# Own tokens and queries behind the last key/value group, and key sums on GpSimd

### What does this kernel compute?

```python
x = x + einsum('bct,bcd->bdt', x, L0_weights[cond])          # x: (128, 32, 256); a 32x32 mixing matrix for each sequence
# attention with a paged cache: k and v of ALL tokens are written, then each row reads the table of its own blocks
q, k, v = x @ Wq.T, x @ Wk.T, x @ Wv.T                       # 8 query heads, 4 key heads, 32 wide
q = rope(rms(q, q_scale), pos); k = rope(rms(k, k_scale), pos)   # pos = kv_lens[b] + t
k_blocks[blk, :, off, :] = k; v_blocks[blk, :, off, :] = v   # blk = pos // 16, off = pos % 16
scores = (q @ k_blocks[block_tables].T) / 16                 # window of 128 positions
x = x + (softmax(scores) @ v_blocks[block_tables]) @ Wo.T
x = x + x @ W.T + scaling * (x @ A[adapter].T) @ B[adapter].T    # low rank 16
x = x + einsum('bct,bcd->bdt', x, L3_weights[subject]) + bias[subject]
```

### Which lines change?

- Group 0 is mixed after projection 2 (before: 1), the lookup of the blocks comes at step 2 (before: 3), and within a step the mixing now comes ahead of it. ScalarE takes roots, misses and distances of a group one step after its squares, behind the copy of the next projection.
- Own tokens follow the last mixing, the queries follow `tail_weights(0)`, and `wq`, `x_own` and the late weights are loaded later. The side product moves from bank 5 to bank 1.
- GpSimd adds the two rotated key parts of groups 1 to 6 after every third cache gather, and it makes the rotation tables of tiles 8 to 31. It no longer waits for a match before a cache gather.
- The first 16 chunks are matched four to a group.

```diff
-MIX_AT = [1, 4, 6, 8, 10, 12, 14, 16]
-MATCH_GROUP = [1 + (c - 1) // 3 if c else 1 for c in range(NCH)]
+MIX_AT = [2, 4, 6, 8, 10, 12, 14, 16]
+MATCH_GROUP = [1 + c // 4 if c < 16 else 5 + (c - 16) // 3 for c in range(NCH)]
...
-        LOOKUP_AT, X1_AT = 3, 12
+        LOOKUP_AT = 2
+        POOL_SUMS = range(1, 7)
...
             load_x(0)
             sp.dma_start(own_ints[:, :], a["own_ints"]).then_inc(S["own_ints_in"], 16)
-            sp.wait_ge(xt_in[0], 16)
             load_x(1)
...
+            sp.wait_ge(xt_in[0], 16)
             load_x(2)
             sp.dma_start(grid[:, :], a["grid"]).then_inc(S["grid_in"], 16)
-            sp.wait_ge(xt_in[1], 16)
-            for r in range(3, XT_RING + 1):
-                load_x(r)
-            sp.dma_start(late[:, LATE["wq"]], a["late"][:, LATE["wq"]]).then_inc(S["wq_in"], 16)
-            sp.dma_start(x_own[:, :, :], a["x_own"]).then_inc(S["x_own_in"], 16)
...
+            for r in range(3, XT_RING + 5):
                 load_x(r)
             for n in range(GROUPS):
                 store_kv(n)
...
                 if n == 1:
                     sp.wait_ge(S["own_eye"], 1)
                     sp.dma_start(mats.rearrange("(k b) e -> b k e", k=2), own_mat_rows[:, :, :]).then_inc(S["own_out"], 16)
+                    sp.dma_start(late[:, LATE["wq"]], a["late"][:, LATE["wq"]]).then_inc(S["wq_in"], 16)
+                    sp.dma_start(x_own[:, :, :], a["x_own"]).then_inc(S["x_own_in"], 16)
...
+                    sp.dma_start(late[:, LATE["wq"].stop:], a["late"][:, LATE["wq"].stop:]).then_inc(S["late_in"], 16)
...
+            for part, at in ((0, slice(1, 3)), (1, slice(0, 4, 3))):
+                if part == 0:
+                    pool.wait_ge(S["sines_done"], 2)
+                    pool.wait_ge(S["gains_ready"], 4)
+                g.tensor_tensor(quarters[:, EARLY:TILES, at, :], sines[:, part, EARLY:TILES, None, :].broadcast_to([P, TILES - EARLY, 2, HALF]),
+                                k_gain[:, part, None, :, :].broadcast_to([P, TILES - EARLY, 2, HALF]), op=ALU.mult).then_inc(S["late_tables_ready"], 1)
...
             for c in range(NCH):
-                if c >= 2:
-                    pool.wait_ge(S["met_done"], c - 1)
                 gather(kv_g[:, c, :], cache_rows, orig_idx[:, c:c + 1], CACHE * BLK, S["orig_in"])
...
+                if c % 3 == 2 and 1 + c // 3 in POOL_SUMS:
+                    n = 1 + c // 3
+                    pool.wait_ge(S["k_turned"], n + 1)
+                    pool.wait_ge(S["k_summed"], n)
+                    if n >= 2:
+                        pool.wait_ge(S["k_scaled"], n - 1)
+                    parts = k_parts[:, n % 2, :].rearrange("p (h j f) -> p h j f", j=2, f=HALF)
+                    g.tensor_tensor(k_sum[:, n % 2, :].rearrange("p (h f) -> p h f", f=HALF), parts[:, :, 0, :], parts[:, :, 1, :],
+                                    op=ALU.add).then_inc(S["k_summed"], 1)
...
                 if s < ROUNDS:
                     project(s)
-                if 0 <= s - X1_AT - 1 < 2:
-                    pe.wait_ge(S["x1_moved"], DC)
-                    project_queries(s - X1_AT - 1)
+                if s in MIX_AT:
+                    mix(group_at(s))
                 if s == LOOKUP_AT:
...
             tail_weights(0)
+            pe.wait_ge(S["side_ready"], 1)
+            mm(bank[1][:, 0:OT], side_l[:, :], sel[0:OWN, SEL["side_i"]], start=True, stop=True).then_inc(S["side_done"], 1)
+            pe.wait_ge(S["x1_moved"], DC)
+            project_queries(0)
+            project_queries(1)
+            pe.wait_ge(S["bias_ready"], 1)
             tail_weights(1)
...
-            for s in range(ROUNDS + 1):
+            for s in range(ROUNDS + 2):
                 if s < ROUNDS:
                     move_y(s)
...
+                if s in MIX_AT:
+                    move_kv(group_at(s))
...
+                if s - 1 in MIX_AT:
+
+                    n = group_at(s - 1)
                     roots(n)
...
-                if s == X1_AT:
-                    for c in range(DC):
-                        act.wait_ge(S["x1_done"], c + 1)
-                        s_.activation(x1T[:, c, :], bank[6 + c][:, :], ACT.Copy).then_inc(S["x1_moved"], 1)
-                if 0 <= s - X1_AT - 1 < 2:
-                    square_queries(s - X1_AT - 1)
+            for c in range(DC):
+                act.wait_ge(S["x1_done"], c + 1)
+                s_.activation(x1T[:, c, :], bank[6 + c][:, :], ACT.Copy).then_inc(S["x1_moved"], 1)
```

More of the change, by code:

```diff
@@ L277, in build @@
             r_col_ready side_ready w_bc_done w_bc_moved blk_done side_done blk_ready w_key_ready bias_ready miss_done met_done
-            orig_ready orig_in late_orig_in new_idx_ready angles_ready sines_done tables_ready gains_ready
+            orig_ready orig_in late_orig_in new_idx_ready angles_ready sines_done tables_ready late_tables_ready gains_ready
             mid_ready warmed pen_sq pen_ready y_done y_moved l0_done kv_moved sq_done ms_done root_done kv_step k_turned k_summed k_scaled paced
@@ L380, in _, with pause @@
             gather(side_rows[:, :], a["side"], own_ints[:, 1:2], NSUB, S["side_gath"])
+            for part, at in ((0, slice(1, 3)), (1, slice(0, 4, 3))):
[4 more added lines that the diff above has]
+                                k_gain[:, part, None, :, :].broadcast_to([P, TILES - EARLY, 2, HALF]), op=ALU.mult).then_inc(S["late_tables_ready"], 1)
+            pauses = [0]
+            def pause():
+                if pauses[0]:
+                    pool.wait_ge(S["paced"], pauses[0])
+                g.memset(idle_area[:, :], 0.0).then_inc(S["paced"], 1)
+                pauses[0] += 1
             pool.wait_ge(S["orig_ready"], 1)
@@ L384, in _ @@
             for c in range(NCH):
-                if c >= 2:
-                    pool.wait_ge(S["met_done"], c - 1)
                 gather(kv_g[:, c, :], cache_rows, orig_idx[:, c:c + 1], CACHE * BLK, S["orig_in"])
[L388 to L393, removed]
-            for c in range(DC):
-                g.tensor_tensor(tail[:, c, P * c:P * c + P], tail[:, c, P * c:P * c + P], ident, op=ALU.add).then_inc(S["w2_eye"], 1)
+                if c == NCH - 6:
+                    pool.wait_ge(S["side_gath"], 16)
+                    pool.wait_ge(S["sel_in"], 16)
+                    g.tensor_tensor(side_l[:, :].rearrange("b (j t) -> b j t", j=BPT), sel[0:OWN, SEL["side_p"]].rearrange("b (j t) -> b j t", j=BPT),
+                                    side_rows[:, None, :].broadcast_to([OWN, BPT, T]), op=ALU.mult).then_inc(S["side_ready"], 1)
+                if c >= NCH - 3 and c < NCH - 1:
+                    if c == NCH - 3:
+                        pool.wait_ge(S["late_in"], 16)
+                        pool.wait_ge(S["more_const_in"], 16)
+                    half = c - (NCH - 3)
+                    g.tensor_tensor(tail[:, half, P * half:P * half + P], tail[:, half, P * half:P * half + P], ident,
+                                    op=ALU.add).then_inc(S["w2_eye"], 1)
+                if c % 3 == 2 and 1 + c // 3 in POOL_SUMS:
[7 more added lines that the diff above has]
+                                    op=ALU.add).then_inc(S["k_summed"], 1)
             pool.wait_ge(S["orig_in"], 16 * NCH)
@@ L403, in _ @@
                 if c < NCH - 1:
-                    if c:
-                        pool.wait_ge(S["paced"], c)
-                    g.memset(idle_area[:, :], 0.0).then_inc(S["paced"], 1)
+                    pause()
         @block.tensor
@@ L480, in _ @@
                     last.then_inc(S["blk_done"], 1)
-                if s in MIX_AT:
-                    mix(group_at(s))
-                if s == X1_AT:
[L485 to L493, removed]
+            pe.wait_ge(S["x_own_in"], 16)
+            pe.wait_ge(S["own_in"], 16 * BPT)
+            pe.wait_ge(S["blk_ready"], 1)
+            pe.wait_ge(S["w_bc_moved"], 2)
+            for c in range(DC):
+                for i in range(OT):
+                    last = mm(bank[6 + c][:, own_tile(i)], x_own[:, i, P * c:P * c + P], bd[:, i, :],
+                              start=True, stop=True)
+                last.then_inc(S["x1_done"], 1)
             def tail_weights(h):
@@ L523, in _ @@
             pe.wait_ge(S["k_turned"], GROUPS)
-            pe.wait_ge(S["side_ready"], 1)
-            mm(bank[5][:, 0:OT], side_l[:, :], sel[0:OWN, SEL["side_i"]], start=True, stop=True).then_inc(S["side_done"], 1)
             for q in range(3):
                 own_x3(q)
-            pe.wait_ge(S["bias_ready"], 1)
             turn_queries(0)
@@ L758, in turn_keys_in_parts @@
                 if 4 * n == EARLY:
-                    dve.wait_ge(S["tables_ready"], 4)
+                    dve.wait_ge(S["late_tables_ready"], 2)
                 if n >= 2:
@@ L768, in sum_keys @@
             def sum_keys(n):
+                if n in POOL_SUMS:
+                    return
+                if n:
+                    dve.wait_ge(S["k_summed"], n)
```

(39 more changed lines are left out.)

### What did one profiled run look like?

One profiled execution on the slowest core, in us unless ns is written; L12 is line 12 of the kernel. 1 busy time (PEld: TensorE's weight loads), 2 busy tenths in 40 slices (PEclk: granted clock), 3 DMA queues, 4 the chain that ended last, 5 costly groups with the idle time before them and its releaser, 6 DMA issues. The chain is left out here.

```text
span 136.7 us, 3035 instructions; the slowest of 8 cores (126.8 to 136.7 us)
## 1 busy us (share of the span) xinstructions
PE 104.7 (77%) x1040; PEld 73.1 (53%) x1040; DVE 87.8 (64%) x292; ACT 76.8 (56%) x204; POOL 67.6 (49%) x93
## 2 busy tenths in 40 slices
PE   6385799929977978199733994867797689999992
PEld 6273478704755747177412573534454466676770
DVE  3888098079769682900569469669669487867640
ACT  3008585482858553911742159949778744867502
POOL 6577002627454572530056069999999999200000
PEclk9999999995999999959995599999999999999999
DMA  0778999999979778180036401111101211300102
GB/s 11 196 193 210 232 334 251 358 352 260 197 216 240 181 135 227 42 218 17 0 60 211 153 9 50 28 39 34 34 16 41 56 52 42 88 0 0 43 0 77
DMA packets 12129, 16.75 MB, mean 123 GB/s; under 512 B 3204, under 2 KB 8297, under 8 KB 12115
## 3 DMA queue, kind: packets, MB, share of 16 engines
q1 hardware_dynamic: 9235, 11.16, 27.6%
q0 software_dynamic: 2448, 5.01, 16.6%
q10 hardware_dynamic: 432, 0.41, 1.1%
HBM read 13.14 MB, written 4.85 MB: 132 GB/s over the span
## 5 line engine op out<-in xcount | busy, mean ns | idle before, releaser
L360 POOL DMA_INDIRECT kv_area<-in_cache,orig_idx x22 | 22.8, 1036 | 36.5 <-DVE winner L746 19.4
L419 PE MATMUL psum<-first,xt_area 128*128 128x256 f32 x128 | 33.6, 416 | 4.3 <-DMA first<-in_first 2.6
L419 PEld LDWEIGHTS psum<-first,xt_area 128*128 128x128 f32 x128 | 25.8, 209 | 11.8 <-DMA first<-in_first 2.9
L360 POOL DMA_INDIRECT kv_area<-new_rows,new_idx x22 | 22.7, 1031 | 9.2 <-DMA new_rows<-kv_o 5.8
L780 DVE TENSOR_REDUCE ssum<-sq 128x16 f32<-128x512 f32 x8 | 5.5, 686 | 22.8 <-ACT sq L964 21.7
L1095 ACT ACTIVATE xt_area<-xt_area,neg_max 128x176 f32<-128x176 f32 x32 | 13.8, 432 | 8.9 <-DVE neg_max L882 6.2
L434 PE MATMUL psum<-y_area,turned 32*32 32x256 f32 x256 | 9.6, 411 | 8.4 <-issue 4.7
L964 ACT ACTIVATE sq<-psum 128x512 f32<-128x512 f32 x8 | 4.8, 597 | 16.7 <-remote 8.6
L957 ACT ACTIVATE y_area<-psum 128x512 f32<-128x512 f32 x16 | 8.9, 581 | 9.3 <-issue 7.2
L894 DVE TENSOR_SCALAR normed<-xt_area,p_inv 128x176 f32<-128x176 f32 x32 | 12.7, 438 | 0.6
L882 DVE CUSTOM_DVE_ANT_0 xt_area<-psum,pen_area 128x176 f32<-128x176 f32 x32 | 9.6, 336 | 2.9 <-PE psum L563 2.8
(11 more groups left out here) (125 smaller groups left out, 182.5 us busy)
## 6 DMA issues: line engine op xcount, KB each, us to landing
xt_area<-in_xT SPq DMA_DIRECT2D x16, 256.0 KB
new_rows<-kv_o SPq DMA_DIRECT2D x8, 512.0 KB, 3.8
late<-in_late SPq DMA_DIRECT2D x1, 768.0 KB
x_own<-in_x_own SPq DMA_DIRECT2D x1, 512.0 KB
out<-y_area SPq DMA_DIRECT2D x4, 128.0 KB, 1.7
kv_area<-in_cache,orig_idx POOLq DMA_INDIRECT x22
kv_area<-new_rows,new_idx POOLq DMA_INDIRECT x22, 2.7
first<-in_first ACTq DMA_DIRECT2D x1, 256.0 KB
```

Source lines behind the costliest of these rows:

```text
L360: g.indirect_dma_start(dst, None, src, bass.IndirectOffsetOnAxis(ap=idx, axis=0), bounds_check=rows - 1, oob_is_err=False).then_inc(sem, 16)
L419: last = mm(bank[r % 2][:, 2 * KV * i:2 * KV * (i + 1)], xt[r % XT_RING][:, c, P * i:P * i + P], wkv[:, c, :], start=c == 0, stop=c == DC - 1)
```

### How long did it take before?

| | before |
|---|---|
| median of 3 runs (lowest to highest) | 138.97 us (138.73 to 139.9) |
| profiled execution, time | 138.5 us |
| its span (slowest core; all cores) | 136.7 us (126.8 to 136.7) |
| busy PE / DVE / ACT / POOL | 104.7 / 87.8 / 76.8 / 67.6 us |
| cache gathers L360, 22: busy, idle before them | 22.8 us, 36.5 us |
| new gathers L360, 22: busy, idle before them | 22.7 us, 9.2 us |
| pauses L406, 21 | 11.4 us |
| key sums L773, 8 | 5.0 us (629 ns each) |

### What was expected?

The train of eight groups was taken to bound the kernel up to the second round of gathers. From 138.97 us, 9 us off for the last store and 2 us back gave 132.0 us, range 128.0 to 136.0.

### Did it help?

Faster: a run takes 7.1% less time than it did.

The changed kernel takes 131.06 us (median of 4 runs, 128.88 to 133.45), the kernel before beside it 139.34 us (138.73 to 139.9). The ratio is 0.929, with a 95% interval of 0.919 to 0.940: 8.3 us faster. Times are medians over all executions of a kernel; in many of them the cores of one die ran longer at a lower recorded clock, so a difference of 1 or 2 us between two kernels settles nothing by itself.

The account below looks back on a forecast made before the run.

Parts of the forecast that it names:

- the block of own tokens and queries: TensorE's x1 and queries between two mixings, a 15.05 us step; taking it out of the train saves about 9.5 us.
- The other steps of the train: TensorE's 0.8 us wait before a mixing shrinks, by ScalarE's earlier copy and fewer VectorE sums: 2 to 3 us over five steps.
- the steady step: The usual time from one mixing to the next in the train of eight groups: 5.56 us (43.88 to 49.44).
- 0.63 us of key sums off VectorE: In six groups VectorE is spared 0.63 us of key sums, which helps shorten TensorE's wait before a mixing.
- The strongest way to the other side: GpSimd becomes slowest, groups wait for sums, new gathers start no earlier, late queries cost 3 us: 141 us; slower by over 1%: 0.04.
- what was set aside: Group 0 mixed a projection later and nearly full DMA engines offset part of the gains, leaving 9 us for the last store.
- the price forecast: Queries ready 8 us behind the first new gather, 5.7 before; with GpSimd's sums delaying late gathers, 2 us in all.
- TensorE catches up in its idle time: In the attention, about 1.1 us idle in each 5 us recovers most of the queries' 2.3 us delay before the last gather.
- its way back: The part of the gain lost to later queries and to gathers held up by GpSimd's sums: 2 us for both.

### Why was the prediction right, and where its steps missed?

**The main cause is the block of own tokens and queries, which stood inside the train of groups.** The prediction was 132.0 us and the time is 131.06. Moving the block alone behind the last group took the kernel before from 139.65 to 134.16 us, and putting the block back into the changed kernel took it from 131.06 to 137.27: 5.5 and 6.2 us, out of 8.3. (Of the 6.2 a part may be a late load of the own rows.)

**The block by itself is worth less than the step around it.** The prediction priced it at 9.5 us, the step of 15.05 us around it less the common 5.56. That was core 3, of the slower die; on core 5, of the other die, the same step was 10.78 us against 4.93, that is 5.9 us. With the block alone moved, core 3 scaled its last keys 5.5 us earlier (75.23 to 69.69), not 9.5, as a step of 7.3 us took the place of the long one. The quicker die gained 5.3 us and the slower 4.5.

**The other steps of the train gave more than the 2 to 3 us counted for them.** The prediction multiplied the steady step, 5.56 us, but on core 3 two earlier steps were 7.78 and 7.21 us. From the second mixing to the sixth the kernel before needed 26.13 us on core 3, and the changed one 19.13 us on core 5, each the slowest of its execution: 7.0 us less. On core 5 of the kernel before it was 21.68 us, so 4.5 of the 7.0 lie between the dies.

**The gap between the dies is a term that the prediction did not have.** Before, the median core of one die took 128.2 us and of the other 135.2; in the changed kernel they took 124.4 and 125.9. On the slower die ScalarE starts its squares later behind the recorded end of a mixing. ScalarE's timeline in the kernel before, core 3 behind the mixing that its record ends at 44.98, and core 5 behind one that ends at 45.85:

```profile
45.72 0.60 ACT L964 ACTIVATE sq<-psum 128x512 f32<-128x512 f32 x1 [1.41 <-PE psum L434]
```

```profile
45.95 0.60 ACT L964 ACTIVATE sq<-psum 128x512 f32<-128x512 f32 x1 [0.75 <-PE psum L434]
```

These are 0.74 and 0.10 us, and the 0.64 us between them is what the steps of the two cores differ by (5.56 and 4.93). Two parts of the change bear on it. ScalarE copies the next projection before roots and misses: with that order alone put back, the changed kernel took 146.03 us, 140.2 us on the slower die and 128.3 on the other. And GpSimd's sums break up its cache gathers: without them, the gathers unbroken, the kernel took 145.69 us, four cores stalled, for up to 24 us between two mixings. With the sums on VectorE and gathers that wait for matches again it took 135.57 us, its dies 8.5 us apart; with two memsets behind every third gather in place of these waits 127.02 us, its dies 2.7 us apart. So the pacing of the gathers is what evens the dies in these kernels; by what path is open. The worth of the copy's order beside the block alone is not settled: 134.57 us after 134.16 by the times, 0.942 after 0.961 by the ratios to the kernel before on different chips.

**The sums on GpSimd relieve nobody.** The prediction counted 0.63 us of key sums off VectorE for each of six groups, as GpSimd adds them now. The timeline of the changed kernel, core 5, GpSimd and then VectorE:

```profile
48.86 1.29 POOL L416 TENSOR_TENSOR k_sum<-k_parts 128x512 f32<-128x512 f32 x1
```

```profile
48.44 0.41 DVE L765 CUSTOM_DVE_ANT_0 met<-w_val,miss_area 128x256 f32<-128x256 f32 x1
...
48.95 1.50 DVE L765 CUSTOM_DVE_ANT_0 met<-w_val,miss_area 128x256 f32<-128x256 f32 x1
```

The match that starts beside the sum takes 1.50 us where its neighbour takes 0.41, so VectorE loses 1.1 us for the 0.63 it is spared. The Trainium skill, "SBUF — State Buffer", section "Who interferes with whom", says that a VectorE instruction with two SBUF inputs contends with a GpSimd instruction that reads SBUF, and not with one that only writes it. The traces agree on both: the match beside the sum ends 0.3 us behind it, and in the kernel with memsets in place of the sums a match beside one takes 0.42 us. What the sums are good for is the pause: with two memsets of 0.54 us in place of each sum and the adding on VectorE, the kernel took 127.02 us (ratio to the kernel before 0.908, with the sums 0.929).

**The strongest way to the other side was half true.** The prediction let GpSimd become the slowest engine only in its case for 141 us. It did become so in the train: three gathers and a sum take 5.02 us a group (sums at 43.84 and 48.86), where TensorE needs 4.67. Its last cache gather lands last, and the first new gather waits 2.85 us for it. From the scaling of the last keys to the first new gather it now takes 6.2 us where it took 4.5, so this path costs 1.7 us of the gain there and does not eat it up.

**The start cost what was set aside, for another reason.** Of 9.5 and 2 to 3 us the prediction kept 9, so it set 2.5 to 3.5 us aside for group 0, mixed a projection later, and for the full DMA engines. The second mixing did start later, in the median of the eight cores at 26.6 us after 23.7, and on core 5 at 28.67. But a large part of that was the lookup, which had been put a step earlier: TensorE waited 3.74 us for block numbers on core 5. With the lookup a step later again the second mixing started at 21.35 us there and the kernel took 128.12 us, 1.2 us less by the ratios and 2.9 by the times.

**The queries came later than forecast, for the price forecast.** Forecast were 8 us behind the first new gather; they came 11.7 us behind it on core 5. TensorE waits 7.15 us there, before it projects them, for late weights that GpSimd adds to between its last gathers. Yet from the first new gather to the end of the span the eight cores need 58.2 us in the median, and 56.3 before: 1.9 us more, where 2 were counted. On core 5 it is 61.0 us. That TensorE catches up in its idle time, as the prediction says, fits this but was not tested.

The forecast time was right in part by luck. It counted 7.5 us for the block with its way back, and moving the block alone gave 5.5. All else together it counted as nothing or slightly negative (2 to 3 us, less the 2.5 to 3.5 set aside), and the rest of the change gave 2.8. So two errors of 2 and some 3 us ran against each other.

### What carries over to other kernels?

Look at all cores before pricing a wait: a step of 15 us on the slowest core was 10.8 on another, and the difference had a cause of its own. Look at every step of a train too, and not only at the steady one. Where an engine reports to a second, which does side work before it releases the first, any lateness is paid in every step; put the release ahead of the side work. Work moved to GpSimd was no relief here, since it read SBUF beside VectorE instructions with two SBUF inputs. Where a run of indirect gathers holds other engines up, try a plain memset between them first.

### What did the runs show of the hardware?

- Some 20 indirect gathers of 128 rows, most of them 1.27 us apart, went with a stall on four cores of one die: ScalarE sat idle for 9.7 to 12.9 us at a stretch before it took a mixing. With 1.12 us of memset behind every third gather the dies were 2.7 us apart. By what path the gathers of a die reach TensorE is open. It is not the order of the loads: with the loads of before the slower die took 130.3 us, with those of the change 130.8, gathers waiting for matches in both.
- Which die is the slower one differs between chips, but on each of the four chips of the experiments one was 5 to 9 us behind in the medians of the kernel before. The records grant the full clock (1.00, the level of 2.4 GHz) on core 3 from 40 to 50 us, so the clock in the records does not tell why its steps are 5.56 us against 4.93 on core 5.
- Two products of the rotation tables on VectorE took 4.65 us together beside two of GpSimd's (3.60 us), and 0.71 us alone in the kernel before. On the three cores of the changed kernel where VectorE made them ahead of GpSimd's, they took 0.71 to 0.74 us.
